# Transformer layer on 8 cores: key and value loads issued by ACT six slots ahead, scaled tiles without waits between them, setup beside the first layer norm

## The chip, the cores and the metric

The kernel runs on all 8 cores of one Trainium2 chip, and each core computes 4 of the 32 sequences by itself; nothing passes between the cores. The time is that of the slowest core, in microseconds (us). Each core has a matrix engine (PE), a vector engine (DVE), a scalar engine (ACT), POOL (GpSimd), and SP, which here issues only DMAs. Every engine works through its own list in order and waits on semaphores for the others.

## What is computed

One pre-norm transformer layer, with x of 32 x 2048 x 1024. All 16 heads share small projection weights of 64 columns.

```python
h = layernorm(x)                               # per token, 1024 wide
xh = h.reshape(b, t, 16, 64)
q  = rms_norm(xh @ W_DQ.T @ W_UQ.T) ; q = [q, q @ W_QR.T]
kv = xh @ W_DKV.T @ W_UKV.T ; k, v = kv[..., :64], kv[..., 64:]
k  = [rms_norm(k), xh @ W_KR.T]
ctx = softmax(causal(q @ k.T / 8)) @ v
x  = x + ctx @ W_O.T
x  = x + gelu(layernorm(x) @ w1 + b1) @ w2 + b2   # 1024 -> 4096 -> 1024
```

The weights are multiplied together once at the start. Since rms_norm only scales a token's head by one number, a query is the normalised x times such a number, and a key is a 64 x 64 product of the scaled x plus another of the plain one.

## The kernel before, in words

Work goes by windows of 512 tokens: 16 windows w per core, four per sequence. Window w attends to its own and all earlier windows of its sequence, so with qb = w mod 4 it has qb + 1 key blocks of 512. A window has 8 head pairs n and a pair 4 slots (one per 128 queries), hence 32 slots. A slot has the scores of a pair (PE L780, row maximum on DVE L1069), and, 6 slots later, the key blocks of the same pair with the transposed scores (PE L807 and L811), the exp on ACT (L1144) and the context (PE L841, L846). Slots are short for qb = 0 and long for qb = 3. The matmuls of the second FFN layer (L926) of an earlier window are spread between them.

`schedule()` writes out the order once, and each engine's program walks the same list. Other work hangs on fixed slots s of a window:

- The next window's four tiles (128 tokens): statistics on DVE in slots 0, 4, 8, 12 (`ln_stats`, L1005), 1/sigma on ACT one slot later (`ln_rstd`), normalising on POOL (`normalise`, xh, L476, followed by the next load of x), transposes to xT issued by SP.
- The second layer norm of the window before: load (xl) by SP in slots 9, 11, 13, 15, statistics on DVE two slots later (L1023), 1/sigma on ACT and x2h on POOL (L485) three later, transposes to x2T by SP four later. The load of tile 2 or 3 waits until x2h of the tile two before is done. All of x of that window must have been stored first by POOL's `residual` (L461, L464), which waits for the transposed context (cxT).
- Slot 20: the burst, the 32 steps of the first FFN layer (L901) and between them 16 projections of the next window (`project`, L865). ACT squares each result (L1158, sq) and copies the values (L1161, vtok); DVE sums the squares once per tile (L1102).
- Slot 21: ACT turns the sums into scale factors (rs, L1170, L1173). Slots 21 to 24: POOL multiplies each tile twice into xq and xk (L542, L545), one buffer each, so a tile waits for both transposes of the tile before (L538, L539). SP issues these transposes to qT and xkT.
- Slots 27 to 30: PE forms the keys from xkT and xT (L877, L879), ACT copies them into kst (L1180, two buffers), SP stores them to memory (k_s, L702).
- Keys and values come back per pair through `load_k` and `load_v` (L424, L435), issued by POOL: the keys of pair n in slot 4n - 2 of the whole list, two slots before their first score, into three buffers; the values in slot 4n + 3, into two. `load_k` waits for the exps of pair n - 3.
- The row maximum of a pair, split in two numbers, is transposed by SP into mrow, two slots before L807 needs it.

At the start SP loads all weights, PE, DVE and POOL prepare products and masks, DVE splits b2 in two parts (L995 to L1003), and then the first window's tiles follow without any attention beside them.

Of the kernel before, what the change touches and what calls it, by code (L numbers as in the profile page):

```python
# [15 lines left out]
H = 16  # L16
# [151 lines left out]
def build_program():  # L168
# [24 lines left out]
    with es:  # L193
# [33 lines left out]
        d_w = sem("d_w")  # L227
        po_chain = sem("po_chain")
# [22 lines left out]
        ac_rs = sem("ac_rs")  # L251
        po_xk = sem("po_xk")
        d_xq = sems("d_xq", 2)
        d_xk = sems("d_xk", 2)
# [3 lines left out]
        d_ks = sems("d_ks", 2)  # L258

        d_kl = sems("d_kl", 3)  # L260
# [61 lines left out]
        with ExitStack() as att:  # L322
# [17 lines left out]
            k_sb = [asb(f"k_sb{i}", [128, T]) for i in range(3)]  # L340
# [6 lines left out]
            xq = asb("xq", [128, D])  # L347
            xk = asb("xk", [128, D])
            sq = asb("sq", [128, 2 * D])
            vtok = [asb(f"vtok{i}", [128, D]) for i in range(2)]  # L350
            kst = [asb(f"kst{i}", [128, 1024]) for i in range(2)]
# [27 lines left out]
        def pool_program(g):  # L379
# [44 lines left out]
            def load_k(n):  # L424
                w, p = divmod(n, NPAIR)
                b, qb = divmod(w, NB)
                i = p // 2
# [4 lines left out]
                g.dma_start(out=k_sb[n % 3][:, 0:512 * (qb + 1)],  # L432
                            in_=k_s[b, p, :, 0:512 * (qb + 1)]).then_inc(d_kl[n % 3], 16)

            def load_v(n):  # L435
                w, p = divmod(n, NPAIR)
                b, qb = divmod(w, NB)
                g.wait_ge(d_vs[0], 16 * (2 * w + 2))
                g.wait_ge(d_vs[1], 16 * (2 * w + 2))
                if n >= 2:  # L440
                    g.wait_ge(pe_pv, units_before(4 * (n - 1)))
                g.dma_start(out=v_sb[n % 2][:, 0:512 * (qb + 1)
                                            ].rearrange("p (t f) -> p t f", f=128),
                            in_=v_s[b, p, :, 0:4 * (qb + 1), :]
                            ).then_inc(d_vl[n % 2], 16)

# [22 lines left out]
            def normalise(n):  # L469
                g.wait_ge(d_x[n % 2], 16 * (n // 2 + 1))  # L470
                g.wait_ge(ac_rstd, n + 1)
                if n >= 4:

                    g.wait_ge(d_xt[n % 4], 16 * (n // 4))
                    g.wait_ge(po_xk, n - 3)
# [34 lines left out]
            for kind, gs, k in schedule():  # L510
# [23 lines left out]
                for nt in scaled_at(gs, 0):  # L534
                    wn, tc = divmod(nt, 4)
                    g.wait_ge(ac_rs, wn + 1)
                    if nt >= 1:
                        g.wait_ge(d_xq[(nt - 1) % 2], 16 * ((nt - 1) // 2 + 1))  # L538
                        g.wait_ge(d_xk[(nt - 1) % 2], 16 * ((nt - 1) // 2 + 1))  # L539
                    xh_h = xh[nt % 4][:].rearrange("p (h f) -> p h f", f=HD)  # L540
                    rs_h = rs[:, tc * 32:(tc + 1) * 32].rearrange("p (h k) -> p h k", k=2)
                    g.tensor_tensor(out=xq[:].rearrange("p (h f) -> p h f", f=HD), in0=xh_h,  # L542
                                    in1=rs_h[:, :, 0:1].to_broadcast([128, H, HD]),
                                    op=ALU.mult)
                    g.tensor_tensor(out=xk[:].rearrange("p (h f) -> p h f", f=HD), in0=xh_h,  # L545
# [8 lines left out]
        def sync_program(sy):  # L554
# [14 lines left out]
                         ).then_inc(d_w, 16)  # L569
            for r in range(4):  # L570
                sy.dma_start(out=b2_raw[32 * r:32 * r + 1, :],
                             in_=b2_d.rearrange("(o f) -> o f", o=1)).then_inc(d_w, 16)
# [54 lines left out]
            for kind, gs, k in schedule():  # L627
# [58 lines left out]
                for nt in scaled_at(gs, 1):  # L686
                    wn, tc = divmod(nt, 4)
                    sy.wait_ge(po_xk, nt + 1)
# [3 lines left out]
                    sy.dma_start_transpose(out=tile_of(qT[wn % 2], tc), in_=xq[:]  # L692
                                           ).then_inc(d_xq[nt % 2], 16)
                    if wn > 0:
                        sy.wait_ge(ac_k3, 4 * wn)
# [13 lines left out]
        def pe_program(t):  # L709
# [196 lines left out]
            def second_layer(w, q):  # L906
# [3 lines left out]
                if q == 0:  # L910
                    t.wait_ge(ac_h, (w + 1) * NHC)
# [349 lines left out]
```

## Time and profile before

| | us |
|---|---|
| median of 3 runs | 4955.05 (4930.93, 4955.05, 5143.08) |
| the profiled execution | 4954.15 |
| its span on core 7, the slowest | 4952.3 |
| first score of window 0 | 137.7 after the start |

The span runs from the first to the last instruction of the core; the execution's own time is 1.85 us more. Times in a trace are counted from the start of the span. A wait is idle time of an engine just before an instruction, put down to what ended it. Work on an engine that nobody waits for costs nothing. A page of the profile gives busy shares first, then a chain of work that ended last; further views give waits, windows of time and single instructions.

### The profile page before, as it was taken

What the parts mean: (1) busy time and instruction counts of PE and PEld (TensorE: products, weight loads), DVE (VectorE), ACT (ScalarE), POOL (GpSimd) and SP (SyncE); (2) the same over time, 40 slices, a digit from 0 to 9 for tenths busy, and PEclk for the clock granted to TensorE, in tenths of its full rate; (3) what the DMA queues carried; (4) which work ended last, traced back from release to release, by engine and by line L of the source; (5) the groups of instructions that cost most, each with busy time, mean ns of one, the idle gap of its engine ahead of it and who ended that gap; (6) DMA issues with size and microseconds to landing.
All of it is one profiled execution on the core that took longest, in us unless ns stands there. A gap on an engine that the chain in (4) does not pass through costs nothing.

```text
span 4952.3 us, 85340 instructions; the slowest of 8 cores (4887.8 to 4952.3 us)
## 1 busy us (share of the span) xinstructions
PE 3896.5 (79%) x30679; PEld 1883.5 (38%) x30679; DVE 1930.5 (39%) x2402; ACT 1996.8 (40%) x2944; POOL 1271.1 (26%) x1006
## 2 busy tenths in 40 slices
PE   1357678888778889789877878889867778978978
PEld 0123333334334444334434334333433434433435
DVE  2242352554314353563323345364421526355320
ACT  1234234454343435445432334445434344544431
POOL 3232331221323222231133223112241413122010
PEclk6558899999889999999978999999979999999989
DMA  3449985455557556455466656545455755544434
GB/s 66 98 112 185 167 170 157 126 140 151 132 153 180 145 152 180 117 135 154 121 159 160 156 152 163 148 124 149 142 139 151 164 159 153 156 126 117 137 106 145
DMA packets 686941, 711.38 MB, mean 144 GB/s; under 512 B 495844, under 2 KB 602372, under 8 KB 653768
## 3 DMA queue, kind: packets, MB, share of 16 engines
q1 hardware_dynamic: 609480, 504.55, 39.7%
q0 software_dynamic: 77056, 201.36, 16.6%
q8 instruction: 262, 4.29, 0.4%
q14 instruction: 143, 1.17, 0.1%
HBM read 504.45 MB, written 117.44 MB: 126 GB/s over the span
## 4 chain that ended last, share of the span: by engine, by line
PE 55%; DMA 13%; DVE 10%; issue 9%; POOL 5%; ACT 5%; SPq 2%; DVEq 0%; ACTq 0%; POOLq 0%
PE ps_f L926 14%; PE ps_f L901 9%; PE ps_t L901 9%; DMA k_sb<-k_s 7%; DVE mcol L1069 6%; PE ps_s L780 6%; PE ps_pv L841 4%; PE ps_t L807 4%; DMA xkT<-xk 3%; PE ps_t L811 3%; PE ps_l L846 3%; POOL xh L476 2%; POOL xk L545 2%; ACT p_t L1144 1%; PE ps_s L865 1%
## 5 line engine op out<-in xcount | busy, mean ns | idle before, releaser
L1069 DVE TENSOR_REDUCE mcol<-ps_s 128x2 f32<-128x1024 f32 (+3 forms) x1280 | 1362.8, 1065 | 1689.9 <-PE ps_s L780 916.4
L1144 ACT ACTIVATE p_t<-ps_t 128x1024 bf16<-128x1024 f32 (+3 forms) x1280 | 1144.6, 894 | 1930.7 <-PE ps_t L825 963.8
L926 PE MATMUL ps_f<-wst,hT 128*128 128x256 bf16 x8192 | 1101.1, 282 | 0.0
L780 PE MATMUL ps_s<-k_sb,qT 64*128 64x512 bf16 (+3 forms) x2560 | 480.9, 368 | 547.4 <-DMA k_sb<-k_s 272.6
L926 PEld LDWEIGHTS ps_f<-wst,hT 128*128 128x128 bf16 x8192 | 747.5, 100 | 397.2 <-issue 291.2
L807 PE MATMUL ps_t<-mrow,aux_w 64*128 64x512 bf16 (+3 forms) x2560 | 476.7, 363 | 121.8 <-ACT kst L1180 49.9
L901 PE MATMUL ps_f<-x2T,wst 128*128 128x512 bf16 x2048 | 483.7, 391 | 76.6 <-DMA x2T<-x2h 66.1
L1102 DVE TENSOR_REDUCE ms<-sq 128x32 f32<-128x2048 bf16 x64 | 146.3, 2286 | 915.6 <-ACT vtok L1161 915.6
L841 PE MATMUL ps_pv<-p_t,v_sb 128*64 128x512 bf16 (+3 forms) x2560 | 500.9, 388 | 0.0
L780 PEld LDWEIGHTS ps_s<-k_sb,qT 64*128 64x128 bf16 x2560 | 138.3, 94 | 920.3 <-issue 920.0
L811 PE MATMUL ps_t<-qT,k_sb 64*128 64x512 bf16 (+3 forms) x2560 | 477.8, 362 | 0.0
L846 PE MATMUL ps_l<-p_t,ones_w 128*64 128x512 bf16 (+3 forms) x2560 | 475.6, 368 | 0.0
L901 PE MATMUL ps_t<-x2T,wst 128*128 128x512 bf16 x2048 | 463.8, 379 | 13.1 <-ACT hT L1219 13.1
L542 POOL TENSOR_TENSOR xq<-xh,rs 128x1024 bf16<-128x1024 bf16 x64 | 121.9, 1904 | 1288.0 <-ACT rs L1173 1011.4
L485 POOL TENSOR_SCALAR x2h<-xl,mv,rstd 128x1024 bf16<-128x1024 f32 x64 | 241.5, 3774 | 512.6 <-ACT rstd L1135 512.3
L476 POOL TENSOR_SCALAR xh<-xln,mv,rstd 128x1024 bf16<-128x1024 f32 x64 | 241.7, 3776 | 360.4 <-ACT rstd L1125 359.7
L461 POOL TENSOR_TENSOR xp<-xp,cxT 128x512 f32<-128x512 f32 x128 | 147.0, 1149 | 698.0 <-DMA cxT<-cx 697.9
L901 PEld LDWEIGHTS ps_f<-x2T,wst 128*128 128x128 bf16 x2048 | 195.8, 100 | 329.5 <-issue 126.0
L901 PEld LDWEIGHTS ps_t<-x2T,wst 128*128 128x128 bf16 x2048 | 191.0, 98 | 247.2 <-issue 32.3
L841 PEld LDWEIGHTS ps_pv<-p_t,v_sb 128*64 128x64 bf16 x2560 | 144.8, 110 | 355.7 <-issue 303.5
L1219 ACT ACTIVATE hT<-ps_t,b1col 128x512 bf16<-128x512 f32 x256 | 175.9, 687 | 235.1 <-PE ps_t L901 235.1
L1219 ACT ACTIVATE hT<-ps_f,b1col 128x512 bf16<-128x512 f32 x256 | 174.8, 687 | 211.7 <-PE ps_f L901 211.5
(125 smaller groups left out, 3022.5 us busy)
## 6 DMA issues: line engine op xcount, KB each, us to landing
wst<-w_s SPq DMA_DIRECT2D x240, 1024.0 KB, 6.1
xln<-x POOLq DMA_DIRECT2D x64, 512.0 KB, 5.9
xp<-x POOLq DMA_DIRECT2D x128, 256.0 KB, 6.2
x2s<-xp POOLq DMA_DIRECT2D x128, 256.0 KB, 3.7
xl<-x2s SPq DMA_DIRECT2D x64, 512.0 KB, 4.8
xr<-x2s SPq DMA_DIRECT2D x64, 512.0 KB, 8.2
y<-xr SPq DMA_DIRECT2D x64, 512.0 KB, 3.7
v_s<-vtok SPq DMA_DIRECT2D x64, 256.0 KB, 2.9
```

The lines of the kernel that those rows point to most:

```text
L476: g.tensor_scalar(out=xh[n % 4][:], in0=xln[n % 2][:], scalar1=mv[n % 2][:, 0:1], scalar2=rstd[n % 2][:], op0=ALU.subtract, op1=ALU.mult). ...
L485: g.tensor_scalar(out=x2h[j % 2][:], in0=xl2[j % 2][:], scalar1=mv2[j % 2][:, 0:1], scalar2=rstd2[j % 2][:], op0=ALU.subtract, op1=ALU.mul ...
L780: i = t.matmul(ps_s[:, hi * 512:hi * 512 + wd], qT[w % 2][r0:r0 + HD, p * 512 + qt * 128:p * 512 + (qt + 1) * 128], k_sb[n % 3][r0:r0 + HD ...
L807: t.matmul(bank[:, hi * 512 + q0:(hi + 1) * 512], aux_w[r0:r0 + HD, :], mrow[m % 2][r0:r0 + HD, q0:512], start=True, stop=False)
L811: i = t.matmul(bank[:, hi * 512 + q0:(hi + 1) * 512], k_sb[m % 3][r0:r0 + HD, kb * 128:(kb + 1) * 128], qT[w % 2][r0:r0 + HD, p * 512 + q0 ...
L841: t.matmul(ps_pv[hi * HD:(hi + 1) * HD, q0:512], v_sb[m % 2][:, kb * 128 + hi * HD:kb * 128 + (hi + 1) * HD], p_t[tb_n % 4][:, hi * 512 + ...
L846: i = t.matmul(ps_l[hi * HD:(hi + 1) * HD, q0:512], ones_w[:], p_t[tb_n % 4][:, hi * 512 + q0:(hi + 1) * 512], start=(kb == 0), stop=(kb = ...
L901: i = t.matmul(bank, wv[:, fc, hc % 4 * 128:(hc % 4 + 1) * 128], x2T[:, fc * 512:(fc + 1) * 512], start=(fc == 0), stop=(fc == NFC - 1))
L926: i = t.matmul(ps_f[:, tc * 256:(tc + 1) * 256], hT[:, kc * 512 + tc * 128:kc * 512 + (tc + 1) * 128], wst[c % RING][:, kc % 16 * 256:(kc ...
L1069: v.tensor_reduce(out=mcol[n % 2][:].rearrange("p (s c) -> p s c", c=4)[:, 2 * qt:2 * qt + 2, k], in_=ps_s[:].rearrange("p (h c) -> p h c" ...
L1144: a.activation(out=p_t[tb_n % 4][:].rearrange("p (h q) -> p h q", q=512)[:, :, q0:512], in_=ps_t[:].rearrange("p (h q) -> p h q", q=512)[: ...
L1219: a.activation(out=hT[:, k * 512:(k + 1) * 512], in_=bank[:, c0:c0 + 512], func=AF.Gelu, bias=b1col[:, k:k + 1]).then_inc(ac_h, 1)
```

## The change

Loads of keys and values move from POOL's list into ACT's. ACT issues the keys of pair n after slot 4n - 6 (after slot 4n - 3 where n is the first pair of a window), into four buffers, and the values of pair n + 2 when pair n's sum is done. The scaled tiles take two xq buffers, and the key's scaling is done in place in xh, whose transpose is waited for by the next normalising of that buffer. Memory for the buffers comes from sq, halved, so that the squares are summed twice per tile, and from kst, now one buffer. DVE computes the statistics of tiles 0 and 1 before its setup, and the split of b2 comes after the first window's projections; PE's first products no longer wait for b1 and b2.

```diff
-            def load_k(n):
-                g.wait_ge(d_ks[i % 2], 16 * (2 * w + i // 2 + 1))
-                if n >= 3:
-                    g.wait_ge(ac_ex, units_before(4 * (n - 2)))
-                g.dma_start(out=k_sb[n % 3][:, 0:512 * (qb + 1)],
...
+            def load_k(n):
+                a.wait_ge(d_ks, 16 * (4 * w + p // 2 + 1))
+                if n >= 4:
+                    a.wait_ge(ac_ex, units_before(4 * (n - 3)))
+                a.dma_start(out=k_sb[n % 4][:, 0:512 * (qb + 1)],
...
-                if -1 <= n < NP - 1 and qt == 2:
-                    load_k(n + 1)
-                if 0 <= n < NP and qt == 3:
-                    load_v(n)
...
                     inverse_sum(b)
+                    if b + 2 < NP:
+                        load_v(b + 2)
                 elif kind == "slot":
+                    for n in range(NP):
+                        if b == 4 * n - (3 if n % NPAIR == 0 else 6):
+                            load_k(n)
+                    if b in (0, 1):
+                        load_v(b)
...
-                    if nt >= 1:
-                        g.wait_ge(d_xq[(nt - 1) % 2], 16 * ((nt - 1) // 2 + 1))
-                        g.wait_ge(d_xk[(nt - 1) % 2], 16 * ((nt - 1) // 2 + 1))
+                    if nt >= 2:
+                        g.wait_ge(d_xq[nt % 2], 16 * (nt // 2))
+                    g.wait_ge(d_xt[tc], 16 * (wn + 1))
...
-                elif kind == "project" and k == 3:
-                    v.wait_ge(ac_vt, 4 * a + 4)
+                elif kind == "project" and k % 2 == 1:
+                    v.wait_ge(ac_vt, 4 * a + k + 1)
...
-                if i >= 2:
-                    a.wait_ge(d_ks[i % 2], 16 * (i // 2))
+                if i >= 1:
+                    a.wait_ge(d_ks, 16 * i)
```

On POOL in window 4, from slot 9 to slot 14, before; k_sb and v_sb are the loads, x2h the second layer norm, xp and cxT the residual:

```order
L476 TENSOR_SCALAR xh2<-xln0,mv0,rstd0 128x1024
L421 DMA xln0<-x 128x1024
L432 DMA k_sb2<-k_s 128x512
L442 DMA v_sb0<-v_s 128x512
L452 DMA xp1<-x 128x4x128
L485 TENSOR_SCALAR x2h0<-xl20,mv20,rstd20 128x1024
L461 TENSOR_TENSOR xp2<-xp2,cxT0 128x512
L464 DMA x2s<-xp2 128x4x128
L476 TENSOR_SCALAR xh3<-xln1,mv1,rstd1 128x1024
L421 DMA xln1<-x 128x1024
L432 DMA k_sb0<-k_s 128x512
L485 TENSOR_SCALAR x2h1<-xl21,mv21,rstd21 128x1024
```

And the same place now:

```order
L453 TENSOR_SCALAR xh2<-xln0,mv0,rstd0 128x1024
L422 DMA xln0<-x 128x1024
L430 DMA xp1<-x 128x4x128
L462 TENSOR_SCALAR x2h0<-xl20,mv20,rstd20 128x1024
L439 TENSOR_TENSOR xp2<-xp2,cxT0 128x512
L442 DMA x2s<-xp2 128x4x128
L453 TENSOR_SCALAR xh3<-xln1,mv1,rstd1 128x1024
L422 DMA xln1<-x 128x1024
L462 TENSOR_SCALAR x2h1<-xl21,mv21,rstd21 128x1024
```

The loads of keys and values are gone from here, and a key load no longer stands behind an xh and its load of x; the rest has kept its order.

On ACT in the same window, around slots 6 to 11, now; p_t is an exp, rl the inverse of a pair's sum, lnv and rstd the layer norms:

```order
L1195 ACTIVATE rl<-ps_l 128x512
L1197 ACTIVATE rl<-rl 128x512
L1141 DMA v_sb0<-v_s 128x512
L1130 DMA k_sb0<-k_s 128x512
L1152 ACTIVATE p_t1<-ps_t 128x2x384
L1152 ACTIVATE p_t2<-ps_t 128x2x256
L1117 ACTIVATE lnv20<-mv20,c_lneps 128x1
L1120 ACTIVATE rstd20<-lnv20 128x1
L1152 ACTIVATE p_t3<-ps_t 128x2x128
L1107 ACTIVATE lnv1<-mv1,c_lneps 128x1
L1110 ACTIVATE rstd1<-lnv1 128x1
```

Both loads of a pair stand behind the inverse of a sum and ahead of the next exps, where ACT had no DMA before.

On DVE at the very start, before; the first copies take the transposed weights out of PSUM:

```order
L959 COPY wuqT<-ps_t 128x256
L960 COPY wqrT<-ps_t 64x64
L961 COPY woT<-ps_t 64x64
L962 COPY b1col<-ps_t 128x32
L964 COPY wukvT<-ps_f 128x1024
```

And now, with the statistics of x ahead of them:

```order
L940 BN_STATS bst0<-xln0 128x6 x2
L947 BN_AGGR mv0<-bst0 128x2
L940 BN_STATS bst1<-xln1 128x6 x2
L947 BN_AGGR mv1<-bst1 128x2
L953 COPY wuqT<-ps_t 128x256
```

The statistics of tiles 0 and 1 moved from behind the whole setup to ahead of its first copy.

## Rows read from the trace of the kernel before

**Rows 1.** Page, busy us (share of the span) and instructions of each engine.

```profile
PE 3896.5 (79%) x30679; PEld 1883.5 (38%) x30679; DVE 1930.5 (39%) x2402; ACT 1996.8 (40%) x2944; POOL 1271.1 (26%) x1006
```

**Rows 2.** Waits, whole span: who, for whom: us in total, times, longest us.

```profile
POOL k_sb L432 <- ACT p_t L1144: 317.1, 25, 70.3
POOL xq L542 <- DMA xkT<-xk: 276.6, 48, 21.7
PE ps_s L780 <- DMA k_sb<-k_s: 272.6, 47, 13.8
...
PE ps_t L877 <- DMA xkT<-xk: 131.9, 13, 38.0
...
PE ps_t L807 <- DMA mrow<-mst: 37.1, 14, 6.6
```

**Rows 3.** Page, chain that ended last, share of the span by line.

```profile
PE ps_f L926 14%; PE ps_f L901 9%; PE ps_t L901 9%; DMA k_sb<-k_s 7%; DVE mcol L1069 6%; PE ps_s L780 6%; PE ps_pv L841 4%; PE ps_t L807 4%; DMA xkT<-xk 3%; PE ps_t L811 3%; PE ps_l L846 3%; POOL xh L476 2%; POOL xk L545 2%; ACT p_t L1144 1%; PE ps_s L865 1%
```

**Rows 4.** Timeline of the start: start us, duration us, engine, instruction [idle before].

```profile
7.58 1.31 POOL L421 DMA_DIRECT2D xln<-x  x2
...
37.16 1.29 DVE L1009 BATCH_NORM_STATS2 bst<-xln 128x6 f32<-128x512 f32 x2
...
50.29 0.59 POOL L421 DMA_DIRECT2D xln<-x  x1 [0.56 <-POOL xh L476]
...
59.03 0.58 ACT L1158 ACTIVATE sq<-ps_s 128x512 bf16<-128x512 f32 x1
...
67.22 0.60 ACT L1158 ACTIVATE sq<-ps_s 128x512 bf16<-128x512 f32 x1 [2.48 <-DVE ms L1102]
...
92.88 1.91 POOL L542 TENSOR_TENSOR xq<-xh,rs 128x1024 bf16<-128x1024 bf16 x1 [28.65 <-ACT rs L1173]
...
126.48 0.58 PE L877 MATMUL ps_t<-xkT,a_bd 128*128 128x512 bf16 x1 [38.00 <-DMA xkT<-xk]
```

**Rows 5.** DMA: issue of xln (KB, us to landing); then kst's and k_sb's tiles.

```profile
xln<-x POOLq DMA_DIRECT2D x64, 512.0 KB, 5.9
...
L702 SPq DMA_DIRECT2D k_s<-kst x64: 359/360/381, 129.5 to 4390.0; - x64
...
DMA to landing us min/median/max: 2.1/2.6/9.7
...
DMA to landing us min/median/max: 2.5/5.8/22.1
```

**Rows 6.** Timeline of window 4, slots 22 to 27: scaled tile 1, first keys.

```profile
1453.65 1.90 POOL L542 TENSOR_TENSOR xq<-xh,rs 128x1024 bf16<-128x1024 bf16 x1 [4.27 <-DMA xkT<-xk]
...
1480.77 0.58 PE L877 MATMUL ps_t<-xkT,a_bd 128*128 128x512 bf16 x1 [11.28 <-DMA xkT<-xk]
```

**Rows 7.** Windows: us, busy of PE, PEld, DVE, ACT, POOL, granted clock, DMA, GB/s.

```profile
1314.80:1319.10 4.30, 4.29 (x32) 2.40 (x34) 2.92 (x6) 0.60 (x1) 1.94 (x2) 0.54 0.34 77
1319.10:1326.50 7.40, 4.79 (x67) 3.08 (x66) 4.12 (x6) 3.61 (x7) 4.99 (x4) 1.00 0.72 254
...
1558.20:1621.80 63.60, 47.98 (x433) 26.40 (x432) 29.70 (x45) 19.99 (x33) 29.02 (x20) 0.89 0.75 166
```

**Rows 8.** PE's waits in windows 4, 8 and 12, slots 7 to 20.

```profile
PE ps_s L780 <- DMA k_sb<-k_s: 30.7, 4, 11.0
...
PE ps_s L780 <- DMA k_sb<-k_s: 31.4, 4, 10.9
...
PE ps_s L780 <- DMA k_sb<-k_s: 25.3, 3, 10.2
```

**Rows 9.** Timeline of window 4, slots 8 to 20, the second layer norm.

```profile
1315.87 1.15 POOL L461 TENSOR_TENSOR xp<-xp,cxT 128x512 f32<-128x512 f32 x1 [4.95 <-DMA cxT<-cx]
...
1326.02 1.29 DVE L1023 BATCH_NORM_STATS2 bst<-xl 128x6 f32<-128x512 f32 x2
...
1337.79 3.77 POOL L485 TENSOR_SCALAR x2h<-xl,mv,rstd 128x1024 bf16<-128x1024 f32 x1 [10.07 <-ACT rstd L1135]
...
1376.09 1.44 PE L901 MATMUL ps_f<-x2T,wst 128*128 128x512 bf16 x3 [5.34 <-DMA x2T<-x2h]
```

More of the change, by code:

```diff
@@ L257, in build_program @@
         ac_k3 = sem("ac_k3")
[L258 to L260 removed]
+        d_ks = sem("d_ks")
+        d_kl = sems("d_kl", 4)
         d_vl = sems("d_vl", 2)
@@ L339, in build_program @@
             xr = [asb(f"xr{i}", [128, D], F32) for i in range(4)]
-            k_sb = [asb(f"k_sb{i}", [128, T]) for i in range(3)]
+            k_sb = [asb(f"k_sb{i}", [128, T]) for i in range(4)]
             v_sb = [asb(f"v_sb{i}", [128, T]) for i in range(2)]
@@ L346, in build_program @@
             xln = [asb(f"xln{i}", [128, D], F32) for i in range(2)]
-            xq = asb("xq", [128, D])
-            xk = asb("xk", [128, D])
-            sq = asb("sq", [128, 2 * D])
+            xq = [asb(f"xq{i}", [128, D]) for i in range(2)]
+            sq = asb("sq", [128, D])
             vtok = [asb(f"vtok{i}", [128, D]) for i in range(2)]
-            kst = [asb(f"kst{i}", [128, 1024]) for i in range(2)]
+            kst = asb("kst", [128, 1024])
             ms = asb("ms", [128, 128], F32)
@@ L872, in keys @@
                 if p0 == 0:
-                    for i in range(2):
-                        t.wait_ge(d_xk[i], 16 * (2 * wn + 2))
+                    for i in range(4):
+                        t.wait_ge(d_xk[i], 16 * (wn + 1))
                 for j in range(2):
@@ L956, in dve_program, with ln_stats @@
         def dve_program(v):
+            def ln_stats(n):
+                v.wait_ge(d_x[n % 2], 16 * (n // 2 + 1))
+                if n >= 2:
+                    v.wait_ge(dv_bn, n - 1)
+                for half in range(2):
+                    i = v.bn_stats(out=bst[n % 2][:, half * 6:half * 6 + 6],
+                                   in_=xln[n % 2][:, half * 512:(half + 1) * 512])
+                i.then_inc(dv_bs, 1)
+                v.wait_ge(dv_bs, n + 1)
+                if n >= 2:
+                    v.wait_ge(po_xh, n - 1)
+                v.bn_aggr(out=mv[n % 2][:], in_=bst[n % 2][:]).then_inc(dv_bn, 1)
+            ln_stats(0)
+            ln_stats(1)
             su_a, su_b = ps_t, ps_f
@@ L1136, in ln_rstd2, with load_v @@
                              ).then_inc(ac_rstd2, 1)
+            def load_k(n):
+                w, p = divmod(n, NPAIR)
+                b, qb = divmod(w, NB)
+                a.wait_ge(d_ks, 16 * (4 * w + p // 2 + 1))
+                if n >= 4:
+                    a.wait_ge(ac_ex, units_before(4 * (n - 3)))
+                a.dma_start(out=k_sb[n % 4][:, 0:512 * (qb + 1)],
+                            in_=k_s[b, p, :, 0:512 * (qb + 1)]).then_inc(d_kl[n % 4], 16)
+            def load_v(n):
+                w, p = divmod(n, NPAIR)
+                b, qb = divmod(w, NB)
+                for i in range(2):
+                    a.wait_ge(d_vs[i], 16 * (2 * w + 2))
+                if n >= 2:
+                    a.wait_ge(pe_pv, units_before(4 * (n - 1)))
+                a.dma_start(out=v_sb[n % 2][:, 0:512 * (qb + 1)
+                                            ].rearrange("p (t f) -> p t f", f=128),
+                            in_=v_s[b, p, :, 0:4 * (qb + 1), :]
+                            ).then_inc(d_vl[n % 2], 16)
             def exp_block(m, kb, unit):
```

129 lines of the change are left out of this document (55 added, 74 removed).

## The prediction

> **What bounds the kernel now.** I first read the page's busy shares [rows 1]: TensorE (PE) is busy 3896.5 us, 79% of the span, and no other engine passes 40%, so what a reader should look for is where PE stands still. The waits come next [rows 2]: PE's dearest single cause is the key load, 272.6 us in 47 waits ahead of the first score of a head pair (L780), then 131.9 us in 13 waits for the transposed scaled tiles (L877). The chain that ended last carries both, 7% and 3% of the span [rows 3]. POOL's two rows say why [rows 2]: its key loads stood 317.1 us behind ACT, and each scaled tile but the first of a window stood behind the transposes of the one before, 276.6 us in 48 waits. Those are the two places the change takes hold of. The third is the start: PE's longest wait of all, 38.0 us, is the one for the first window's scaled tiles, and before it the first square on ACT comes only at 59.03 us [rows 4].
>
> **The start.** Before, DVE does all setup and the bias split, then at 37.16 the statistics of tile 0 [rows 4]. From there to the issue of the load of tile 3 (50.29) are 13.1 us, and to the first square (59.03) 8.7 more. Now DVE takes tiles 0 and 1 first; they were issued at 7.58 and such a load lands in 5.9 us, so the statistics begin at about 13.5, the load of tile 3 goes out at 26.6 and the first square comes at 35.4: 23.6 us earlier. DVE's setup, which these two tiles hold up by 3 us at most, was over by 37.16 with the bias split in it and is now without; I cost the delay at nothing, since the weights' products are then ready before the first projection needs them; if the loads come late the setup is late by as much (0 to 5 us). The reduction of the squares is cut in two halves of about 1.15 us; ACT waited 2.48 us for a whole one [rows 4]. It now waits twice per tile, some 0.5 us more at the half and 1.3 less at the end, and half a reduction less before the final logarithm: 0.7 x 4 + 1.2 = 4 us. The scaled tiles: from the first scaling at 92.88 to PE's release at 126.48 went 33.6 us. Without waits between tiles it is 8 scalings of 1.91 = 15.3, and the last transposes, about 3.5: 19 us, so 14.5 less. Against it stands the single key staging buffer: four copies in a row with nothing between, each now behind a store that lands in 2.6 us [rows 5], cost 2 us. Together **40 us**.
>
> **Scaled tiles in the other windows.** 131.9 - 38.0 = 93.9 us. In window 4, tile 1 stood 4.27 us behind the transposes of tile 0, and so did two more, until PE was released at 1480.77 after 11.28 us [rows 6]. Three times 4.3 to 5 us go, 14 us of chain. That exceeds every one of these waits by itself but for window 0, yet in the windows of the shortest slots (0, 4, 8, 12) the key wait ahead of slot 24 and the mask-row wait at slot 26, which used to overlap the chain, go as well and PE comes earlier by 4 to 8 us; about 4.5 us of wait stays in each. So 93.9 - 18 = **76 us**. The mask-row waits are 37.1 us in 14 [rows 2]. SP issues those rows in one order with the scaled tiles' transposes and stands behind late tiles, so some go with them: between 0 and 37, I take **20 us**.
>
> **Key loads.** Moved from POOL at two slots ahead of use to ACT at six (three for the first pair of a window), with a fourth buffer. A landing takes 5.8 us in the median and 22.1 at worst [rows 5]; slots 9 to 11 of window 4, among the shortest, took 7.4 us, 2.5 each [rows 7], so six are 15 us, and the wait should go in nearly all of the 47 cases. The wait on the buffer is free: ACT's own exps of the pair four earlier lie ahead of it in its order.
> What is late next? In windows 4, 8 and 12 it is the second layer norm. The waits in their slots 8 to 20 sum to 30.7 + 31.4 + 25.3 = 87.4 us [rows 8]. But there the burst of the first FFN layer needs four x2h tiles, each 3.77 us on POOL [rows 9]. In window 4 the last residual of the window before started at 1315.87, behind the transposed context and not behind PE [rows 9]; the first x2h load landed in time for DVE at 1326.02; ACT reached its rstd only after PE's key wait, so x2h began at 1337.79. Now it can begin at about 1328. From there POOL has four x2h, one xh (as long), two residuals (1.15 and the issue of a store, some 2.5 each) and a few more issues: 5 x 3.77 + 2 x 2.5 + 2 = 26 us, to 1354, and 5.5 for the transposes give 1359.5, against PE's real start at 1376.09. So 16.5 us are won there and not 30.7: over the three windows 48 of 87, and **39 are given back** as a longer wait for x2T. In window 0 I give back 4 for mask rows, which are now nearer. Where slots are longer it is otherwise: slots 11 to 19 of window 5 took 63.6 us with POOL busy 29.0 [rows 7], and without their key waits, 13 us, still take 50; so the rest is won in full. 272.6 - 39 - 4 = **230 us**.
>
> **The clock.** After the key wait ahead of slot 8 in window 4 the granted clock was 0.54 for 4.3 us, then 1.00 [rows 7], near 1.2 and at 2.4 GHz: some 2 us of PE time lost. Outside the three stretches of rows 8 there are 36 key waits, 185 us, 5.1 us each; a shorter wait does not always let the clock fall, so I take 0.8 us of each: **28 us**, with bounds 0 and 72.
>
> **What is added.** ACT now issues 256 loads. The trace does not show ACT issuing one; the nearest rows are SP's, 0.36 us for a store of the same size [rows 5], and nothing excludes that it is quite hidden. 256 x 0.36 = 92 us at most and nothing at least; ACT is busy 40% and its exp is waited for only in short slots, so I take 15. The single staging buffer: ACT waits in order until the store before has landed, 2.6 us after its issue, and queued behind it are exps for which PE waits; the copies come a slot apart (4 us and more), so 0 to 1 us for each of 45: 5. POOL loses 256 issues of 0.55 us, which is not on PE's path except in the 26 us above, where it is counted. The bias split moves to a place where DVE is idle, and the in-place scaling adds no instruction: nothing.
>
> **The sum.** 40 + 76 + 20 + 230 + 28 - 20 = 374, and 3 more from the projections of window 0, whose 15 waits have the same halves as at the start: 377. The profiled execution took 4954.15 us, 4952.3 of it the span, and lies within 1 us of the median of the runs, 4955.05. 4954 - 377 = 4577; I say **4580**.
>
> A rule that speaks against part of this: the Trainium skill (DMA: Bandwidth & Descriptors, "Issuing engines are not separate DMA queues") says that DMAs of all issuing engines run on the same 16 DMA engines and interleave, and that another issuing engine saves only the time of issuing. By that rule the move from POOL to ACT would by itself give PE nothing; my sum takes nothing for the engine, only for the slot, and rival C is what is left if that is wrong.
>
> **Rivals.**
> A. Less is given back: x2h does not hold the bursts (39 and 18 come back) and ACT's issues hide: 4577 - 57 - 20 = 4500. For it speaks that POOL is 26% busy [rows 1]; against it the 26 us counted out above.
> B. More is given back: the x2h chain, or another one on DVE or ACT in their fixed order, also holds the bursts where the window before has short slots, and half of the other 185 us of key waits turns into waits for x2T or score reductions: 4577 + 92 + 14 of clock = 4683. For it: such chains work in lockstep, every engine in a fixed order.
> C. The change does not do what it says for keys: ACT runs behind PE, its issue is not early, and the loads land no sooner. Only the start and the scaled tiles pay: 4577 + 230 + 28 = 4835. Against it: six slots are 15 us even where slots are shortest.
> D. Slower: loads now start together with SP's mask-row transposes and delay them. PE waited up to 6.6 us for a mask row [rows 2], and there are 128. Beyond the slack of about two slots, a delay of 377 / 128 = 3.0 us in every pair eats the gain; at 4.0 it is 4577 + 512 = 5089. Against it: only 14 of 128 wait now at all, with the same bytes moving.
>
> **How the numbers follow.** The forecast has 0.58 (by itself 4530 to 4640), A 0.12, B 0.22, C 0.05, D 0.02, and 0.01 for no change. From 4500 to 4700 the range takes in A, the forecast and B, and reaches over the bounds of the clock and of ACT's issues (up 28 and 77, down 44 and 15). About 2%, 99 us, is what can be told from no change; A, B, C and the forecast all lie beyond it: faster 0.95, within 2% 0.03, slower 0.02.
>
> **What would show it.** In the changed kernel's trace: the first square near 35 us and the first score near 98; the key row of the waits under 30 us; the xkT row at about 24 + 18; a wait for x2T in windows 4, 8 and 12, or for score reductions that stand behind the x2h chain on DVE, of about 15 us each where x2T took 5.3 in window 4 [rows 9]; a granted clock near 1.00 where slot 8 of window 4 showed 0.54; ACT's issue near 0.36 us. The forecast is wrong if waits for x2T, for score reductions or for exps grow by more than 60 us in sum, or if the key row stays above 100.

## The result, and the profile after

The changed kernel takes 4657.24 and 4667.32 us in its first session and 4651.79 and 4661.25 in a second. Against the kernel before, run beside it each time, the ratio is 0.9432 (95% interval 0.9324 to 0.954) and then 0.9445 (0.9408 to 0.9481): faster by some 5.6%, some 275 us where 377 were forecast. The cores of one die, or of both, ran at a lower clock in part of the executions of either kernel, so the plain medians of the first session (5068.11 after, 5049.07 before) say nothing on the change; the ratios leave those executions out, and the profile below, of the second session, is of core 3, whose die was not affected (span 4644.3 us).

Page of the changed kernel, busy us of each engine, as in [rows 1]:

```profile
PE 3832.1 (83%) x30679; PEld 1859.5 (40%) x30679; DVE 1953.6 (42%) x2466; ACT 2008.7 (43%) x2944; POOL 1134.8 (24%) x750
```

PE is busy 64 us less for the same 30679 instructions: the granted clock was 0.907 on the core profiled before, the slowest, and is 0.939 here. Its idle time fell from 4952.3 - 3896.5 = 1055.8 us to 812.2, by 243.6, where the forecast had taken out some 349 (377 less the 28 of clock). The waits say where the missing 105 are.

Waits of the changed kernel over the whole span (who, for whom: us in total, times, longest us), which answer to [rows 2]:

```profile
PE ps_s L756 <- DVE mcol L1051: 290.2, 381, 3.7
PE ps_t L783 <- DMA mrow<-mst: 110.9, 25, 12.7
PE ps_t L783 <- ACT kst L1187: 69.8, 60, 4.7
...
PE ps_f L877 <- DMA x2T<-x2h: 61.3, 9, 30.9
DVE bst L1005 <- DMA xl<-x2s: 60.0, 15, 12.3
...
PE ps_t L783 <- ACT p_t L1152: 46.1, 109, 1.7
...
PE ps_t L853 <- DMA xkT<-xh: 33.9, 4, 25.1
```

PE has no row for k_sb any more: all of the 272.6 us are gone. The row for xkT fell from 131.9 to 33.9. But the wait for the mask row (L783, before L807) rose from 37.1 to 110.9, and three groups of short waits grew too: score reductions from 250.6 to 290.2, key copies from 49.9 to 69.8, exps from 31.0 to 46.1 (the lower figures from the same view of the kernel before). That is 148 us of waits that were not there. The forecast had itself counted on some 63 of new waits (39 and 4 given back, 20 added), and on 20 less at the mask row: 148 - 63 + 20 is about what is missing. DVE also waits three times as long for xl (19.1 us before).

The start, timeline of the changed kernel (start us, duration us, engine, instruction [idle before]), beside [rows 4]:

```profile
13.37 1.29 DVE L940 BATCH_NORM_STATS2 bst<-xln 128x6 f32<-128x512 f32 x2 [13.37 <-DMA xln<-x]
...
26.50 0.59 POOL L422 DMA_DIRECT2D xln<-x  x1 [0.56 <-DMA xln<-x]
...
33.80 0.58 ACT L1165 ACTIVATE sq<-ps_s 128x512 bf16<-128x512 f32 x1
...
87.79 0.58 PE L853 MATMUL ps_t<-xkT,a_bd 128*128 128x512 bf16 x1 [25.07 <-DMA xkT<-xh]
...
99.51 0.29 PE L756 MATMUL ps_s<-k_sb,qT 64*128 64x128 bf16 x2
```

Nearly every instant is the forecast one: statistics at 13.4 (13.5), load of tile 3 at 26.5 (26.6), first square at 33.8 (35.4), first score at 99.5 (98) instead of 137.7.

Now window 4, where the key waits of [rows 8] lay. First the kernel before, around its longest key wait (timeline, same columns):

```profile
1324.79 1.22 SPq L579 DMA_TRANSPOSE xT<-xh  x1
...
1325.89 0.55 POOL L432 DMA_DIRECT2D k_sb<-k_s  x1
...
1326.15 1.33 SPq L659 DMA_TRANSPOSE cxT<-cx  x1
...
1327.58 0.71 SPq L677 DMA_DIRECT2D xl<-x2s  x1
...
1335.29 0.29 PE L780 MATMUL ps_s<-k_sb,qT 64*128 64x128 bf16 x2 [10.98 <-DMA k_sb<-k_s]
...
1336.87 1.18 SPq L652 DMA_TRANSPOSE mrow<-mst  x1
```

The key load that PE waits for was one of a crowd: xT, the key, cxT and xl started within 2.8 us of each other, and PE was released 9.4 us after the key's issue. The mask row went out at 1336.87, after PE's release, when most of the crowd had landed, and PE did not wait for it. The same place in the changed kernel:

```profile
1201.06 1.22 SPq L554 DMA_TRANSPOSE xT<-xh  x1
...
1202.43 1.66 SPq L634 DMA_TRANSPOSE cxT<-cx  x1
...
1204.24 1.28 SPq L627 DMA_TRANSPOSE mrow<-mst  x1
...
1211.54 0.61 PE L783 MATMUL ps_t<-mrow,aux_w 64*128 64x512 bf16 x2 [4.41 <-DMA mrow<-mst]
...
1216.74 3.41 SPq L554 DMA_TRANSPOSE xT<-xh  x1
...
1220.30 2.44 SPq L634 DMA_TRANSPOSE cxT<-cx  x1
1220.68 1.28 DVE L1005 BATCH_NORM_STATS2 bst<-xl 128x6 f32<-128x512 f32 x2 [3.23 <-DMA xl<-x2s]
...
1223.51 2.16 SPq L627 DMA_TRANSPOSE mrow<-mst  x1
...
1230.55 0.61 PE L783 MATMUL ps_t<-mrow,aux_w 64*128 64x512 bf16 x2 [4.12 <-DMA mrow<-mst]
```

The key is there long before, PE runs on for two short slots, and so the mask row now starts while the crowd is still in flight and is the one that lands last, some 7 us after its issue. The crowd stayed, and PE waits for another of its members. In the second stretch a member holds DVE as well: it stands 3.23 us for xl, and the next split of a row maximum and its mask row come after that.

### The profile page after: what moved, and what is told of

Read it like the earlier page. It is cut to its first block, busy times and chain, and to the rows that moved or that the text cites. A ratio compares the mean times of both kernels' runs of the same rounds, so it can differ in the third digit from the quotient of the medians.

```text
span 5006.7 us, 85479 instructions; the slowest of 8 cores (4797.4 to 5006.7 us)
## 1 busy us (share of the span) xinstructions
PE 4259.4 (85%) x30524; PEld 1965.6 (39%) x30679; DVE 1958.7 (39%) x2466; ACT 2007.7 (40%) x2944; POOL 1134.2 (23%) x750
## 4 chain that ended last, share of the span: by engine, by line
PE 67%; DVE 10%; issue 6%; DMA 6%; ACT 5%; POOL 3%; SPq 2%; ACTq 0%; DVEq 0%; POOLq 0%
PE ps_f L904 19%; PE ps_t L877 10%; PE ps_f L877 10%; DVE mcol L1051 7%; PE ps_s L756 7%; PE ps_pv L817 5%; PE ps_t L783 5%; PE ps_t L787 4%; PE ps_l L822 4%; ACT p_t L1152 2%; DMA cxT<-cx 1%; DMA mrow<-mst 1%; PE ps_s L841 1%; ACT kst L1187 1%; POOL xh L453 1%
## 5 line engine op out<-in xcount | busy, mean ns | idle before, releaser
L904 PE MATMUL ps_f<-wst,hT 128*128 128x256 bf16 x8192 | 1217.9, 302 | 0.0
L904 PEld LDWEIGHTS ps_f<-wst,hT 128*128 128x128 bf16 x8192 | 792.8, 106 | 473.7 <-issue 322.4
L756 PE MATMUL ps_s<-k_sb,qT 64*128 64x512 bf16 (+3 forms) x2560 | 508.6, 391 | 260.4 <-DVE mcol L1051 238.2
L783 PE MATMUL ps_t<-mrow,aux_w 64*128 64x512 bf16 (+3 forms) x2560 | 507.7, 388 | 213.0 <-DMA mrow<-mst 106.0
L877 PE MATMUL ps_f<-x2T,wst 128*128 128x512 bf16 x1986 | 533.4, 427 | 80.7 <-DMA x2T<-x2h 62.3
L1087 DVE TENSOR_REDUCE ms<-sq 128x16 f32<-128x1024 bf16 x128 | 156.1, 1220 | 990.7 <-ACT vtok L1168 990.7
L877 PE MATMUL ps_t<-x2T,wst 128*128 128x512 bf16 x2000 | 520.6, 418 | 18.5 <-ACT hT L1233 11.8
L817 PE MATMUL ps_pv<-p_t,v_sb 128*64 128x512 bf16 (+3 forms) x2560 | 525.8, 407 | 0.0
L787 PE MATMUL ps_t<-qT,k_sb 64*128 64x512 bf16 (+3 forms) x2560 | 514.2, 391 | 0.0
L822 PE MATMUL ps_l<-p_t,ones_w 128*64 128x512 bf16 (+3 forms) x2560 | 504.6, 391 | 0.0
```

Source lines behind the costliest of these rows:

```text
L756: i = t.matmul(ps_s[:, hi * 512:hi * 512 + wd], qT[w % 2][r0:r0 + HD, p * 512 + qt * 128:p * 512 + (qt + 1) * 128], k_sb[n % 4][r0:r0 + HD ...
L783: t.matmul(bank[:, hi * 512 + q0:(hi + 1) * 512], aux_w[r0:r0 + HD, :], mrow[m % 2][r0:r0 + HD, q0:512], start=True, stop=False)
L787: i = t.matmul(bank[:, hi * 512 + q0:(hi + 1) * 512], k_sb[m % 4][r0:r0 + HD, kb * 128:(kb + 1) * 128], qT[w % 2][r0:r0 + HD, p * 512 + q0 ...
L817: t.matmul(ps_pv[hi * HD:(hi + 1) * HD, q0:512], v_sb[m % 2][:, kb * 128 + hi * HD:kb * 128 + (hi + 1) * HD], p_t[tb_n % 4][:, hi * 512 + ...
L822: i = t.matmul(ps_l[hi * HD:(hi + 1) * HD, q0:512], ones_w[:], p_t[tb_n % 4][:, hi * 512 + q0:(hi + 1) * 512], start=(kb == 0), stop=(kb = ...
L877: i = t.matmul(bank, wv[:, fc, hc % 4 * 128:(hc % 4 + 1) * 128], x2T[:, fc * 512:(fc + 1) * 512], start=(fc == 0), stop=(fc == NFC - 1))
```

## The experiments

Times are set against the changed kernel by the ratio to the kernel before run in the same session; 0.001 of it is 4.9 us.

**The changed kernel again** (e1), the source of the profile above.

> The changed kernel once more. Both theories: 4655 to 4670 us, 0.943 of the kernel before. Theory M (the gain that is missing against the forecast turned into waits of PE for the mask row): the mask-row row of the waits stands above 80 us where the kernel before showed 37. Theory X (the second layer norm gives more back than the 39 us worked out): mask row under 50, and the waits for x2T, score reductions and exps more than 60 us above the kernel before.

Ratio 0.9445, mask-row wait 110.9, x2T 61.3 against 66.1 before. M holds, and X does not: the mask row is not under 50, and x2T, score reductions and exps together are 50 us above the kernel before, not over 60. But X is not empty. In windows 4, 8 and 12 (248.5, 249.6 and 247.6 us before; 228.6, 228.9 and 229.2 now) PE's waits for the mask row rose from 18.2 to 67.1 us, for score reductions from 6.8 to 33.8 and for key copies from 9.0 to 17.0, while x2T's stayed (17.7 and 17.8).

**All of the loads undone** (e12): POOL issues them again, at the old slots, into three buffers; start, scaled tiles and the single staging buffer stay changed.

```diff
...
+                if -1 <= n < NP - 1 and qt == 2:       # in POOL's list
+                    load_k(n + 1)
+                if 0 <= n < NP and qt == 3:
+                    load_v(n)
...
-                        if b == 4 * n - (3 if n % NPAIR == 0 else 6):
-                            load_k(n)
...
```

> The changed kernel with its loads wholly as in the kernel before: POOL, two slots ahead, three key buffers; start, scaled tiles and single staging buffer stay changed. By the forecast's sum the loads are worth 230 + 28 - 15 and part of the 20 for mask rows: 4890 to 4920. Theory exchange (when the key waits go, over a third of them comes back as mask-row waits and as short waits for score reductions, exps and key copies): 4790 to 4840.

Waits of this kernel:

```profile
PE ps_s L783 <- DVE mcol L1078: 249.5, 358, 2.3
PE ps_s L783 <- DMA k_sb<-k_s: 234.8, 41, 17.8
...
PE ps_t L810 <- DMA mrow<-mst: 33.2, 10, 5.5
```

4777, ratio 0.9689 (0.9664 to 0.9715): the loads are worth 0.0244, 120 us (some 20 more or less by the two intervals), less than either theory said. Of 234.8 us of key waits about half is exchanged: with the loads changed the mask row costs 78 us more and the score reductions 41. The key wait was 272.6 us before, and 258.4 on core 3 of that kernel, so 24 to 38 us of it went with the start and the scaled tiles; that POOL no longer stands behind transposes ahead of its loads would explain it, but is not shown. The mask row hardly got better by the scaled tiles (37.1 to 33.2).

Where the exchange is shows in the windows, here 4 and 5 of this kernel and then of the changed one (windows view, from a window's first score to the next one's: us, busy of PE, PEld, DVE, ACT, POOL, granted clock, DMA share, GB/s):

```profile
1189.37:1427.35 237.98, 175.53 (x1392) 88.64 (x1401) 61.92 (x100) 93.55 (x154) 77.05 (x59) 0.88 0.58 151
1427.35:1677.91 250.56, 213.06 (x1719) 110.46 (x1728) 105.27 (x138) 102.50 (x162) 78.22 (x60) 0.95 0.68 171
```

```profile
1147.64:1376.24 228.60, 176.71 (x1402) 88.08 (x1402) 60.22 (x100) 94.55 (x154) 68.61 (x44) 0.89 0.61 158
1376.24:1611.27 235.03, 210.01 (x1729) 108.40 (x1728) 104.80 (x138) 103.07 (x162) 69.37 (x44) 0.97 0.72 183
```

Windows 5, 9 and 13 get shorter by 15.5, 11.5 and 13.9 us, 41 in all, and had 38 of key waits (13.1, 17.2, 8.1): nothing comes back there. Windows 4, 8 and 12 get shorter by 9.4, 11.4 and 15.0, 36 of the 100 they had (30.4, 35.3, 34.6), and windows 0, 1 and 2 by 42 of 93.

**Engine, buffer and lead apart** (e5, e6, e2, e3). In e5 POOL at the old slots with four buffers, in e6 ACT at the old slots with three, in e2 ACT at the old slots with four, in e3 POOL six slots ahead with four.

```diff
...
+                    n, qt = divmod(b, 4)               # e2, e6: in ACT's list
+                    if -1 <= n < NP - 1 and qt == 2:
+                        load_k(n + 1)
+                    if 0 <= n < NP and qt == 3:
+                        load_v(n)
...
+                for m in range(NP):                    # e3: in POOL's list
+                    if gs == 4 * m - (3 if m % NPAIR == 0 else 6):
+                        load_k(m)
...
```

> The changed kernel with its loads back on POOL at the old slots (two ahead, value one), the four key buffers kept: only the buffer is left of the change to the loads. Theory buffer (before, the third buffer made the load wait for ACT's exps, 317 us on POOL, and this is what came late): PE's key wait under 90 us, 4650 to 4720. Theory engine (POOL comes to its issue late by its own work): key wait above 150 us and 4760 or more.

> Loads issued by ACT at the old slots with three key buffers as in the kernel before: only the engine is left. Theory buffer: the buffer holds the load up as it did, key wait above 150 us and 4760 or more. Theory engine: as with four buffers on ACT at these slots, key wait 60 to 110 us, 4670 to 4710, since ACT's own exps stand ahead of the load in its order and nothing is waited for.

> Key and value loads stay on ACT, with four key buffers, but go out two slots ahead (value: one slot) as in the kernel before. Theory lead (the forecast: only the slot matters): PE's key wait is back at 200 us or more, and the time rises by 180 to 260 us to 4840 to 4920. Rival engine (ACT as issuer and the fourth buffer matter, since POOL's issue stood behind ACT and behind its own work): key wait under 80 us, time under 4740. For theory M the mask-row wait tells what makes the row late: if it is the loads that now start six slots ahead, it falls to 45 us or less; if it is PE coming earlier to each slot, it falls only by what the key waits cover.

> Key and value loads six slots ahead with four buffers as in the changed kernel, but issued by POOL. Theory lead: PE's key wait stays under 20 us and the time within 2% of the changed kernel, 4600 to 4760; POOL now stands behind ACT for the buffers and its x2h and scaled tiles come later, which may cost up to 60 us. Rival engine: key wait above 100 us and more than 4760.

Waits of e5, then of e2, then of e3:

```profile
POOL v_sb L443 <- PE ps_l L849: 383.3, 33, 23.5
...
PE ps_s L783 <- DMA k_sb<-k_s: 233.1, 42, 17.5
...
PE ps_t L810 <- DMA mrow<-mst: 35.9, 10, 8.8
```

```profile
PE ps_t L783 <- DMA mrow<-mst: 98.1, 20, 11.9
...
PE ps_s L756 <- DMA k_sb<-k_s: 76.5, 23, 10.6
```

```profile
PE ps_t L814 <- DMA mrow<-mst: 149.1, 25, 12.6
```

| loads by | slots ahead | key buffers | us | PE's key wait | mask-row wait |
|---|---|---|---|---|---|
| POOL (e12) | 2 | 3 | 4777 | 234.8 | 33.2 |
| POOL (e5) | 2 | 4 | 4778 | 233.1 | 35.9 |
| ACT (e6) | 2 | 3 | 4692, 4718 | 101.8 | 88.3 |
| ACT (e2) | 2 | 4 | 4683 | 76.5 | 98.1 |
| POOL (e3) | 6 | 4 | 4660 | none | 149.1 |
| ACT (changed) | 6 | 4 | 4657 | none | 110.9 |

The lead alone (e3) does as much as engine and lead together. The engine alone leaves some 25 us with four buffers (e2, a single time) and 77 us of key waits. The fourth buffer alone gives nothing, since on POOL the value load now waits 383 us for PE's context with the next key load behind it in the list. At the old slots ACT as issuer alone gives some 80 to 95 us (e5 to e2). The Trainium skill (DMA: Bandwidth & Descriptors, "Issuing engines are not separate DMA queues") has another issuer save only the time of issuing. With six slots of lead the runs agree (4660 us on POOL, 4657 on ACT); at the old slots the engine makes a difference of 80 to 95 us, and beside the issue itself (0.55 us on POOL, 0.33 on ACT) the trace shows the time that the rule leaves out: what stands ahead of the issue in the engine's list, those 383 us on POOL.

The last two columns are the exchange itself: the less PE waits for keys, the more it waits for the mask row. With the loads late on ACT it waits 98 us too, so it is not the six slots of lead that make the row late. That alone does not clear the loads of rival D, since a pair is four slots and a load moved by four meets the next mask row in the same place (in window 4 a key load goes out 3.4 us ahead of the third row in the changed kernel and 4.1 in e2). The trace does for the most part: in windows 4, 8 and 12 of the changed kernel the key and value loads had landed before the mask row went out in 22 of 24 cases. In e3 POOL issues them 1 to 4 us ahead of the third and fourth row of these windows, they are in flight beside it, and the mask row costs 149 us in all: there D may have a share.

**The scaled tiles undone** (e4).

```diff
-                    if nt >= 2:
-                        g.wait_ge(d_xq[nt % 2], 16 * (nt // 2))
+                    if nt >= 1:
+                        g.wait_ge(d_xq[(nt - 1) % 2], 16 * ((nt - 1) // 2 + 1))
+                        g.wait_ge(d_xk[(nt - 1) % 4], 16 * ((nt - 1) // 4 + 1))
```

> The changed kernel with one part undone: each scaled tile again waits for both transposes of the tile before. By the forecast's sum 76 us of the windows and 14.5 of the start come back: 4735 to 4755, and the wait for xkT in all is 130 us or so. Rival (the chain is covered by the mask-row wait at slot 26 and the second layer norm): less than 40 us, under 4700.

4741, ratio 0.9623 (0.9594 to 0.9653): 88 us, where the sum had 76 and 14.5. The wait for xkT rises only to 97.8, not 130, and the mask row's by 19.

**Does DVE's order make the mask row late?** (e8) In the short windows DVE splits the row maximum at once, and no longer behind the next pair's first score.

```diff
-                    if qt == 0 and k == 0 and n >= 1:
+                    if qt == 0 and k == 0 and n >= 1 and qb_of(n - 1) > 0:
                         split_max(n - 1)
...
                         row_max(a // 4)
+                        if qb_of(a // 4) == 0:
+                            split_max(a // 4)
```

> The changed kernel, where in windows 0, 4, 8 and 12 DVE splits the row maximum right behind the maximum itself instead of behind the first score of the next pair, and ahead of the second layer norm's statistics. Theory order: each mask row goes out 1.3 us earlier, and some 5 us where the statistics stood between, and the mask-row waits fall by 25 to 45 us, 4610 to 4635. Theory congestion: the row only queues earlier, less than 15 us.

Timeline of this kernel in window 4:

```profile
1197.03 0.20 DVE L1030 TENSOR_TENSOR mst<-m,mst 128x8 bf16<-128x8 f32 x1
...
1197.93 5.10 SPq L634 DMA_TRANSPOSE cxT<-cx  x1
...
1203.81 1.93 SPq L627 DMA_TRANSPOSE mrow<-mst  x1
...
1212.86 0.61 PE L783 MATMUL ps_t<-mrow,aux_w 64*128 64x512 bf16 x2 [8.39 <-DMA mrow<-mst]
```

4655, ratio 0.9417 (0.9394 to 0.944), an interval that overlaps the changed kernel's; mask-row wait 107.3. The split was ready at 1197.23, ahead of the statistics, but SP issued the row only at 1203.81: it stood behind cxT, whose issue alone took 5.1 us, and xl. Here the wait had moved one engine on.

**SP's order** (e10): the row of slot 24 ahead of the second scaled tile.

```diff
...
+                if s == 23 and 0 <= w and w + 1 < NW:
+                    mask_row(n)
                 for nt in scaled_at(gs, 1):
```

> The changed kernel, where SP issues the mask row of slot 24 ahead of the second scaled tile's transposes instead of behind them. In the changed kernel's trace this row leaves 6 to 14 us after its split in windows 1, 4, 8 and 12, since SP stands behind the tile. Theory order (this quarter of the mask-row waits, some 30 us, is SP's order): it falls by 20 to 30 and the time to 4625 to 4640. Rival (the wait for xkT or for key copies takes its place): under 10 us.

Ratio 0.9436 (0.9408 to 0.9463), the same. PE's wait for the row that was moved, used in slot 26, fell from 33.5 to 23.1 us, but for the row used in slot 18 it rose from 34.0 to 56.6, so the mask row's in all was 119.9, and xkT's rose from 33.9 to 48.3. The rival holds, and the row two pairs earlier takes more than xkT.

**One slot more** (e9).

```diff
-LAG = 6
+LAG = 7
```

> The changed kernel with key blocks seven slots behind their scores instead of six: each mask row has one slot more from its split to its use (2.5 us in the short windows). If the row is simply late for its two slots, the mask-row waits fall from 111 to 50 to 75 us and the time by 30 to 50, to 4605 to 4630. Rival (the stretch is bounded by all of its transfers together, the wait moves to x2T, statistics or scores): mask-row waits fall but the time stays within 15 us.

Waits of this kernel:

```profile
PE ps_s L756 <- DVE mcol L1051: 387.0, 377, 13.4
...
DVE bst L1005 <- DMA xl<-x2s: 128.2, 24, 11.7
...
PE ps_t L783 <- DMA mrow<-mst: 44.6, 12, 11.7
```

4738 and 4740, slower by some 80 us, which neither theory had. The mask row's wait did fall, to 44.6. But the last contexts of a window, and behind them cxT, the residual and the loads of xl, also come a slot later; DVE stands 128 us at the statistics of xl, and PE's scores behind DVE, 97 us more.

**The next window's first layer norm out of the short slots** (e7: two slots apart; e13: consecutive; e15: consecutive in windows 4, 8, 12, two apart in window 0, else four). The whole edit is the step of `tile_at`.

```diff
-    tc, r = divmod(s - k, 4)
+    tc, r = divmod(s - k, 2)                                     # e7; 1 in e13
+    tc, r = divmod(s - k, {0: 2, 4: 1, 8: 1, 12: 1}.get(w, 4))   # e15
```

> The changed kernel with the next window's first layer norm (load, statistics, x-hat, transpose of four tiles) two slots apart instead of four, so that its transfers leave slots 9 to 16, where in windows 4, 8 and 12 the mask row lands 6 to 10 us after its issue. Theory congestion (the DMA engines are full in these slots and the mask row, cxT and x2T land late for it): mask-row waits of windows 4, 8, 12, 67 us in all, fall by half or more and the time by 40 to 70, to 4590 to 4620. Theory order (the row is made late by DVE's and SP's order): within 20 us of the changed kernel.

> The changed kernel with the next window's first layer norm in consecutive slots, so that its four transposes lie in slots 2 to 5, before the short slots begin. Theory transposes (the row lands late because xT's transposes and x-hat on POOL stand in the same slots and the same chain): mask-row waits, 111 us in the changed kernel and 65 with tiles two slots apart, fall to 55 or less, 4610 to 4630. Rival (the gain of two slots was all): 4630 to 4645; if the loads of these tiles, now one slot apart, hold the scores up on DVE: above 4650.

> The changed kernel with the next window's first layer norm in consecutive slots in windows 4, 8 and 12 only, two slots apart in window 0 and four apart, as before, in all others. If the gains seen apart add: 10 to 12 us in each of windows 4, 8 and 12 and 8 in window 0, so 4600 to 4620, with mask-row waits of 65 us or less and DVE's wait for xln under 30 us. If the loss with consecutive tiles everywhere came from somewhere else than the other windows: above 4640.

e7: 4636, ratio 0.939 (0.9348 to 0.9432), some 27 us less than the changed kernel, with intervals that overlap. Its mask-row wait is 65.2, but in windows 4, 8 and 12 it fell from 67.1 to 41.2, by less than the half expected, and score reductions rose to 321.6: neither theory's time came. e13: 4683, ratio 0.9476 (0.9423 to 0.9529). Its waits:

```profile
PE ps_s L756 <- DVE mcol L1051: 369.5, 399, 10.2
...
DVE bst L940 <- DMA xln<-x: 100.0, 26, 13.1
...
PE ps_t L783 <- DMA mrow<-mst: 66.1, 18, 11.5
```

DVE now stands 100 us at the loads of x, which come a slot after each other, and scores stand behind it: the third case of its expectation. e15: 4615 to 4631, ratio 0.9375 (0.9347 to 0.9402), which lies wholly below the changed kernel's interval of the second session, though it overlaps e7's: the fastest version here that moves all of its data. Its time is up to 11 us above what was expected, and so are its mask-row wait, 84.3, and DVE's wait for xln, 40.0.

**All three** (e11): e7, e9 and e10 together.

> Tiles two slots apart, key blocks seven slots behind, and the mask row of slot 24 first on SP, together. If the three act on different waits, their gains add: 19 for the tiles, 20 to 50 for the slot, 10 to 30 for the order: 4560 to 4610. If one bound lies behind all of them (the transfers of the stretch): no better than 4620.

4679, ratio 0.9486 (0.9463 to 0.9508), slower than e7 alone: the loss of the seventh slot (e9) outweighs the rest (score reductions 336.4, xkT 63.4, mask row 34.1).

**The crowd's bytes** (e14): most loads of xln and of the weights move an eighth of their columns, and of xp a quarter of its rows.

```diff
...
+                f = D if n < 8 else D // 8              # xln
...
+                c = 4 if n < 16 else 1                  # xp
...
+                e = 4096 if w == 1 else 512             # weights
...
```

> The changed kernel with the same instructions in the same order, but the copies made small: xln loads from tile 8 on move an eighth of their columns, xp loads from pair 16 on a quarter of their rows, weight loads from window 2 on an eighth; the rest of these buffers keeps older data, so the output is not the reference's. Theory copies (the bytes that share the DMA engines make the row land late): mask-row waits of windows 4, 8 and 12, 73 us in the changed kernel, fall to 36 or less, 4590 to 4620. Theory transposes or chain: they stay above 55 and the time within 20 us of 4655.

Waits of PE in windows 4, 8 and 12 (1147.6 to 1376, 2247.5 to 2476 and 3350 to 3579 us) of the changed kernel, then in the same windows of this one:

```profile
PE ps_t L783 <- DMA mrow<-mst: 22.0, 4, 7.9
...
PE ps_t L783 <- DMA mrow<-mst: 22.0, 4, 6.6
...
PE ps_t L783 <- DMA mrow<-mst: 23.1, 4, 7.7
```

```profile
PE ps_t L786 <- DMA mrow<-mst: 13.3, 4, 7.2
...
PE ps_t L786 <- DMA mrow<-mst: 10.6, 4, 5.7
...
PE ps_t L786 <- DMA mrow<-mst: 10.1, 3, 6.7
```

4594 and 4597, some 60 to 70 us less, and 67.1 us of mask-row waits (not 73, as the expectation has it) became 34.0, with every instruction in its place. So the bytes of the copies beside it make about half of the row's lateness in these windows. The other half stays with bytes cut. What makes it is open: e8 and e10 changed one link of the order of DVE and SP each and won nothing, and no run took the wait away without adding another.

## Why the prediction was half right

The times compared, 4652 to 4667, lie in the range given (4500 to 4700) and above the forecast's own (4530 to 4640); the gain was some 100 us short. The step that failed is what comes back when the key waits go: the prediction let 43 us return, 39 of them at x2T, and had the mask row get better by 20. The runs show about half of the key waits returning, 78 us at the mask row and 41 at score reductions (e12).

- *The start, 40*: the first score came 38.2 us earlier, and each instant named came within 2 us. Right, though by parts that cancel: the first square came 25.2 us earlier (23.6), the halved reductions gave 1.5 (4), the scaled tiles 11.9 (14.5), and the staging buffer cost 0.5 (2). The bias split, costed at nothing, now runs on DVE beside the first scalings on POOL, which took 2.08 to 2.90 us there and 1.91 us each after it.
- *Scaled tiles, 76, and 14.5 at the start*: e4 gives 88. Right, and for the windows the reason too: xkT's waits after the start sum to 33.9 - 25.1 = 8.8 us, under the 18 left for them.
- *Mask-row waits, "between 0 and 37, I take 20"*: this term failed in sign. PE's wait there rose by 74 us. It was bounded by what stood in the row before, as if a wait could only go; with the scaled tiles alone (e12) it hardly moved, and with the loads changed it tripled.
- *Key loads, 272.6 - 39 - 4 = 230*: that the wait goes is right to the last microsecond. That 43 come back is not, in size and for the most part in place. In windows 4, 8 and 12 the mask row's wait rose by 49 us, score reductions, the other place named, by 27, key copies by 8, and x2T's not at all. All loads together gave 120 us (e12) where the sum had 230 + 28 - 15, and 24 to 38 of the key wait went with the rest of the change. The step behind the error is the reading of [rows 5 and 8]: I took the loads as issued too late and asked which chain was next on POOL. The timeline of window 4 shows a load in a crowd that released PE only 9.4 us after its issue; an earlier issue takes one member out and leaves the rest, and e14 gives the crowd's bytes half of what the mask row then costs.
- *"The rest is won in full"* in the longer slots: right for windows 5, 9 and 13 (41 us gained from e12 to the changed kernel, 38 of key waits), not for the first sequence, where windows 1 and 2 gained 31 of 52. The mask row costs 19 us there where e12 has 1; why it is late there no run separates.
- *The clock, 28*: PE's busy time fell by 64 us between the two profiled cores, and by 49 from core 3 before (3881.2) to core 3 now. From e12 to the changed kernel, where only the loads differ, it falls by 14 and 20 us on cores 1 and 3 (on core 3 from 3851.9), so the 28 taken for them is somewhat high and well inside its bounds. It is not 1.00 around slots 8 to 12 of window 4, as I had named for a check:

```profile
1202.66:1236.26 33.60, 19.83 (x192) 11.36 (x193) 14.28 (x28) 9.68 (x20) 18.27 (x12) 0.80 0.81 201
```

(windows view of the changed kernel: us, busy of PE, PEld, DVE, ACT, POOL, granted clock, DMA share, GB/s.) PE is busy 59% of this stretch and gets 0.80; DMA is at 0.81.
- *What is added, 20*: ACT's issue takes 0.33 us, near the 0.36 taken (duration min/median/max in ns):

```profile
L1130 ACTq DMA_DIRECT2D k_sb<-k_s x128: 326/326/1736, 93.1 to 4345.1; - x128
```

The wait for key copies rose by 20, of which 14 also stand in e12, where the loads are undone: the single staging buffer costs more than the 5 taken.
- *The rivals*: A's condition came true, x2T gives nothing back, and its time did not. B said that a chain in fixed order holds the bursts and that half of the other key waits turns into waits for x2T or score reductions, and gave 4683. D said that mask rows become late, and gave far more. The result is near B's size with D's victim, so neither mechanism as it was written. D's own, that the loads hold up the row, fits few of the rows of the changed kernel (2 of 24 in the short windows).
- *The signs named*: the prediction was to be wrong if waits for x2T, score reductions or exps grew by more than 60 us in sum, or if the key row stayed above 100. They grew by 50 and the key row is gone; neither sign had the mask row in it.

## What to carry to other kernels

A wait for a transfer that starts together with others can be a wait for the whole crowd: before it is struck out, look at what else is issued within a few microseconds and who waits for each. Here that held in the short windows and not in windows 5, 9 and 13. Where every engine walks a fixed list, try to move work out of the crowded stretch (e15): a fix at one link (e8, e10) can hand the wait to the next, and more slack at one end (e9) can take it from the other. The engine that issues a load matters by what it waits for earlier in its list.

## What was not expected of the hardware

The issue of one transpose by SP took 1.18 to 1.33 us in the rows above of the kernel before, but 3.41 us (xT) and, in e8, 5.10 us (cxT) in the crowd of the changed one, and in e8 the mask row stood behind it on SP, ready since 1197.23. Over the whole changed kernel the issue of xT took 1.22 to 9.33 us, with a median of 1.23. The mask row's landing, always the same bytes, ranged in the changed kernel from 2.4 to 14.0 us with a median of 3.6:

```profile
DMA to landing us min/median/max: 2.4/3.6/14.0
```

With the copies beside it cut down (e14) its median was 2.6 us.
